# Attention with a sparse FFN on one core: first tile's sixteenth pair turned from attention's own buffer, last output weights and their scale two steps earlier

## The diff under test

The last four pairs of the first tile are transposed when pair 15 is there; that pair is now read from the SBUF buffer `o[:, 0, 0, :]` that attention wrote (window 30's, first tile), and no longer from its DRAM copy, so its load (`last_in`) goes. The last two halves of the output weights are made at steps 241 and 243 (before 243 and 245), and the sum, norm and scale at 244, 245 and 246 (before 246, 247 and 248). In VectorE's list the first DMA unit's low part stands behind the low weights of pairs 8 and 9, before it stood behind those of 8 to 11.

```diff
-        OUT_AT = {w * WIN + (3 if w else 2): w for w in range(WINS - 1)} | {(WINS - 2) * WIN + 5: WINS - 1}
+        OUT_AT = {w * WIN + (3 if w else 2): w for w in range(WINS - 2)} | {(WINS - 2) * WIN + 1: WINS - 2, (WINS - 2) * WIN + 3: WINS - 1}
-        SUM_AT, NORM_AT, SCALE_AT = STEPS - 10, STEPS - 9, STEPS - 8
+        SUM_AT, NORM_AT, SCALE_AT = STEPS - 12, STEPS - 11, STEPS - 10
                 if c == CHUNKS - 1:
-                    pe.wait_ge(last_in, 16)
+                    pe.wait_ge(o_ready, BLK * (WINS - 1))
                 for k in range(CP):
                     q = CP * c + k
-                    mm = nc.tensor.transpose(back[:, k * P:(k + 1) * P], o_of(0, q // PG)[:, q % PG * P:(q % PG + 1) * P], ident[:])
+                    kept = o[:, 0, 0, :] if q == PAIRS - 1 else o_of(0, q // PG)[:, q % PG * P:(q % PG + 1) * P]
+                    mm = nc.tensor.transpose(back[:, k * P:(k + 1) * P], kept, ident[:])
             pool.wait_ge(o_out[0], 16 * (WINS // 2))
-            load_first(0, 1, PAIRS - 1, PAIRS, last_in)
             load_first(1, 1, PG, PAIRS, one_in[1])
                 if s == STEPS:
-                    for p in range(POOL_PAIRS + 1, 3 * PAIRS // 4):
+                    for p in range(POOL_PAIRS + 1, PAIRS // 2 + 2):
                         out_low(p)
                     unit_low(0)
+                    for p in range(PAIRS // 2 + 2, 3 * PAIRS // 4):
+                        out_low(p)
```

More of the change, by code:

```diff
@@ L754, in attention @@
             sem(n) for n in ("woh_ready", "wol_ready", "pool_scaled", "pool_woh", "pool_wol"))
-        first_in, second_in, last_in, back_mm, bh_ready, bl_ready = (
-            sem(n) for n in ("first_in", "second_in", "last_in", "back_mm", "bh_ready", "bl_ready"))
+        first_in, second_in, back_mm, bh_ready, bl_ready = (
+            sem(n) for n in ("first_in", "second_in", "back_mm", "bh_ready", "bl_ready"))
         one_in = [sem(f"one_in{g}") for g in range(G)]
@@ L1067, in _ @@
                     if absorb_at(s):
-                        if u < 5 and new_pair(w) is not None:
+                        if new_pair(w) is not None:
                             absorb(new_pair(w))
```

## The computation

```python
# x: (2, 1024, 512); 32 heads, q_nope 128, q_rope 64, v 128, q rank 192, kv rank 64; causal
xn = layernorm(x)
q = rms_norm(xn @ wq_a.T, q_norm_w) @ wq_b.T          # split in q_nope, q_pe (rotated)
kv = xn @ wkv_a.T                                     # split in kv_c, k_pe (rotated)
kv_up = rms_norm(kv_c, kv_norm_w) @ wkv_b.T           # k_nope, v
probs = softmax(causal((q_nope @ k_nope.T + q_pe @ k_pe.T) * scale))
attn = (probs @ v).reshape(b, s, 32 * 128) @ wo.T
x4 = silu(x1) * x2                                    # x1, x2 = split(xn @ w12.T + b12)
out = x + attn + x4 @ w3.T + b3
```

## The kernel as it stood

| what | value |
|---|---|
| time, median of 3 | 1350.32 us (1345.74 to 1350.7) |
| profiled execution | 1346.2 us, span 1344.3 us |
| TensorE busy | 1251.6 us, 93% |
| VectorE, ScalarE, GpSimd busy | 79%, 72%, 64% |
| granted TensorE clock, 1155 to 1160 us | 0.87 |
| granted TensorE clock, 1160 to 1165 us | 0.50 |
| granted TensorE clock, 1175 to 1195 us | 1.00 |
| one DMA transpose of a unit, issue to landing | 6.6 us median, 4.3 to 10.3 |

### One profiled run, no edit

One profiled execution on the slowest core, in us unless ns is written; L12 is line 12 of the kernel. 1 busy time (PEld: TensorE's weight loads), 2 busy tenths in 40 slices (PEclk: granted clock), 3 DMA queues, 4 the chain that ended last, 5 costly groups with the idle time before them and its releaser, 6 DMA issues.

```text
span 1344.3 us, 32849 instructions
## 1 busy us (share of the span) xinstructions
PE 1251.6 (93%) x12984; PEld 816.6 (61%) x12984; DVE 1056.1 (79%) x1639; ACT 968.4 (72%) x1708; POOL 856.6 (64%) x849
## 2 busy tenths in 40 slices
PE   4999996999999999999999999999999998799997
PEld 2555543666667676676767667676766666444443
DVE  5765525899999999999999999999999999732221
ACT  5655625888888888898888889888888988421210
POOL 0124406788788787887878887797888887412221
PEclk9999998999999999999999999999999999899999
DMA  7122016799999989999889999999898999899994
GB/s 280 32 100 66 24 63 141 121 187 179 171 177 163 176 161 178 179 172 176 164 169 155 184 179 172 186 158 182 159 174 166 165 171 192 194 247 233 244 242 95
DMA packets 560649, 221.05 MB, mean 164 GB/s; under 512 B 504753, under 2 KB 540081, under 8 KB 559601
## 3 DMA queue, kind: packets, MB, share of 16 engines
q1 hardware_dynamic: 549072, 191.42, 74.8%
q0 software_dynamic: 11424, 27.54, 8.0%
HBM read 52.17 MB, written 25.17 MB: 58 GB/s over the span
## 4 chain that ended last, share of the span: by engine, by line
PE 39%; DVE 22%; ACT 9%; issue 8%; DMA 4%; POOL 2%; ACTq 0%; DVEq 0%; POOLq 0%
DVE shift_sb L1265 8%; DVE prob_hl_sb L1271 8%; PE proj L938 6%; DMA prob_t_sb<-prob_hl_sb 3%; ACT prob_hl_sb L1092 3%; PE score_long L952 3%; PE flip L965 3%; PE score_long L1034 3%; PE score_long L953 3%; PE score_long L1036 3%; PE score_long L954 3%; PE score_long L1035 3%; PE acc L984 2%; PE acc L986 2%; DVE ptl_short_sb L1277 2%
## 5 line engine op out<-in xcount | busy, mean ns | idle before, releaser
L1271 DVE TENSOR_TENSOR prob_hl_sb<-prob_long_sb,prob_hl_sb 128x1024 f16<-128x1024 f32 (+3 forms) x256 | 358.9, 1402 | 0.0
L1265 DVE TENSOR_REDUCE shift_sb<-score_long 128x1 f32<-128x1024 f32 (+3 forms) x256 | 259.8, 1015 | 33.4 <-PE score_long L955 33.3
L1084 ACT ACTIVATE prob_long_sb<-score_long,shift_sb 128x1024 f32<-128x1024 f32 (+3 forms) x256 | 244.8, 956 | 54.2 <-DVE shift_sb L1265 53.4
L1092 ACT ACTIVATE prob_hl_sb<-prob_long_sb 128x1024 f16<-128x1024 f32 (+3 forms) x256 | 230.6, 901 | 1.6 <-DMA prob_t_sb<-prob_hl_sb 1.6
L1206 POOL TENSOR_TENSOR qf_res<-qf_res,cosT_res 64x512 f32<-64x512 f32 x124 | 190.1, 1533 | 8.5
L1210 POOL TENSOR_TENSOR qf_res<-qf_res,rot_res 64x512 f32<-64x512 f32 x124 | 184.2, 1486 | 9.5
L952 PE MATMUL score_long<-key_hi_res,qh_res 128*128 128x512 f16 (+3 forms) x512 | 176.5, 345 | 3.7 <-PEq L47 3.3
L986 PE MATMUL acc<-ch_res,prob_t_sb 128*128 128x65 f16 x1664 | 177.6, 193 | 0.0
L985 PE MATMUL acc<-cl_res,prob_t_sb 128*128 128x64 f16 x1664 | 177.3, 192 | 0.0
L984 PE MATMUL acc<-ch_res,prob_t_sb 128*128 128x65 f16 x1664 | 177.3, 194 | 0.0
L1192 POOL TENSOR_TENSOR ql_res<-qf_res,qh_res 128x512 f16<-128x512 f32 x124 | 141.3, 1159 | 54.4 <-ACT qh_res L1104 54.2
(11 more groups left out here) (257 smaller groups left out, 3245.2 us busy)
## 6 DMA issues: line engine op xcount, KB each, us to landing
rot_res<-qf_res POOLq DMA_DIRECT2D x256, 64.0 KB, 3.2
kept_o<-o_sb SPq DMA_DIRECT2D x32, 512.0 KB, 4.1
wo_sb<-wo SPq DMA_DIRECT2D x16, 512.0 KB, 4.6
prob_t_sb<-prob_hl_sb SPq DMA_TRANSPOSE x286, 4.6
x_sb<-x SPq DMA_DIRECT2D x4, 1024.0 KB, 7.0
y_sb<-x SPq DMA_DIRECT2D x16, 256.0 KB, 3.4
kept_y<-y_sb SPq DMA_DIRECT2D x16, 256.0 KB, 2.0
key_hi_res<-kept_o SPq DMA_DIRECT2D x8, 512.0 KB, 6.8
```

Source lines behind the costliest of these rows:

```text
L1084: nc.scalar.activation(prob[kind][:, s % 2, 0:width(s, kind)], score_of(s, kind), ACT.Exp, bias=shift[:, s % (2 * WIN), kind:kind + 1], sc ...
L1092: nc.scalar.activation(prob_hl[:, s % NHL, 0:n], prob[LONG][:, s % 2, 0:n], ACT.Copy).then_inc(hi_ready, 1)
L1265: nc.vector.tensor_reduce(shift[:, s % (2 * WIN), kind:kind + 1], score_of(s, kind), AX.X, ALU.min).then_inc(shift_ready[kind], 1)
L1271: nc.vector.tensor_tensor(prob_hl[:, s % NHL, n:2 * n], prob[LONG][:, s % 2, 0:n], prob_hl[:, s % NHL, 0:n], ALU.subtract).then_inc(lo_rea ...
```

## Forecast, written ahead of the run

TensorE's list was taken to set the time at the end of attention. Gains of 3.9, 1.8 and up to 4.4 us (10.1 at most), less 1 to 2 for VectorE's list, net 8: 1350.3 - 8 = 1342.3 us, range 1337 to 1348.5.

## On the chip

The edit hardly moved the run time (+0.3%).

The changed kernel takes 1352.78 us, the median of 20 runs (1349.21 to 1358.97), against 1350.19 us before in the same series (20 runs, 1345.17 to 1354.01). The ratio is 1.003, 95% interval 1.0016 to 1.0044 (that of the two medians is 1.0019): slower by 0.3%, where 0.6% faster had been forecast.

The account below looks back on a forecast made before the run.

Parts of the forecast that it names:

- The step that failed: End of attention: GpSimd, which waited 2.6 us for the scale, starts its seven weights that much earlier.
- The load's 3.9 us gone in full: End of attention: TensorE's 3.9 us stop for pair 15's load goes entirely, as window 30's outputs lie in SBUF by then.
- TensorE's 1.8 us for GpSimd's low weight gone: End of attention: TensorE's 1.8 us stop for a low weight goes, as GpSimd starts its weights 2.6 us earlier.
- 4.4 us from the clock: After the load wait: about 21 matmuls at 0.43 us regain up to 4.4 us if the clock holds.
- VectorE's list costs 1 to 2 us: End of attention: the unit put between low weights delays pairs 10 and 11 by 1.2 us; 1 to 2 us in all.
- The strongest way to no gain: End stage: idle spots behind VectorE keep the clock down (4.4 us), transposes land about 3.7 us later; 1350 us.
- A start moved forward moves the end by as much: Output tiles: 15 tiles run at 10.8 us each, so an earlier start should move the end equally.

## Afterwards

### Why the prediction was wrong

**The main cause.** The change moved the norm matmul (over the output weights, it gives their scale) from step 247 to step 245 in TensorE's list. It multiplies with `ones`, a matrix of ones that GpSimd fills only at the end of its query work. TensorE works in order, so it stood still there for 6.3 us, 7.7 us with the lower clock behind it. That used up what the removed load gave back, so that TensorE came to the first output tile 1.65 us later than before, counted from step 241. This was tested in kernels in which every DMA transpose is two plain copies of the same bytes. There the changed kernel took 0.9971 of the kernel before; with only sum, norm and scale put back to their old steps 0.9931 (1340.36 us), with the fill moved ahead of GpSimd's loop 0.9949 (1341.43 us), and with the fill moved later, so that the wait was 11.9 us, 1.0005 (1349.03 us). Each has an interval of 0.002 to 0.003 on either side; the latest and the earliest fill are clearly apart, the fill in its place and ahead of the loop are not.

**The step that failed** is that GpSimd, which waited 2.6 us for the scale, would start its seven weights that much earlier. It read a wait for the scale as slack that an earlier step of the norm would give back, and put the price of the earlier norm to TensorE at nothing. But the scale comes from the norm, and the norm needs an operand out of GpSimd's own list. Before, the fill was done at 1116.2 us and the norm matmul ran at 1118.53, 2.3 us later: that was all the room there was, less than one step of TensorE (2.9 to 4.4 us around there), and the norm moved by two. Even these 2.3 us brought GpSimd nothing. VectorE makes the scale behind its work on the next step's scores, which TensorE delivered behind the stall, so the scale came 7.7 us behind the norm matmul, before 5.3. GpSimd's first weight started 8.2 us after the fill before and 8.3 after, and it waited 2.7 us for the scale still. With the fill moved ahead (and copies) that wait was gone, and GpSimd started 1.1 us sooner than in the kernel before with copies, not 2.6, since making the last weights earlier had put its own list 1.4 us back. The prediction had listed who waits for the scale, and not what the norm waits for; the diff shows no `ones`, but the function that computes the norm begins with a wait for it.

**The load's 3.9 us gone in full: right.** TensorE has no wait at the last turning (the transposes of the first tile's last four pairs), which stands 6.45 us behind step 256 and not 10.6. With copies, the load taken away without the early norm gave 0.9947 and 0.9953 of the kernel before, against 0.9976 with it: 3 to 4 us.

**TensorE's 1.8 us for GpSimd's low weight gone: so it came, for another reason.** GpSimd was not earlier; TensorE was later by the stall. In the kernels with copies that have no early norm the 1.8 us are there again; with the early norm and the fill moved ahead they are gone.

**4.4 us from the clock, for about 21 slow matmuls of the end stage: about half of it.** The clock held at the turning (1.00 in 1160 to 1175 us, where it had been 0.50 at and behind it), but fell again in 1175 to 1180 us, so that eight matmuls of the last `first_sums` ran at 0.43 us, against 20 before; 12 fewer at 0.21 us each make 2.5 us, an estimate. Behind the new stall it was granted at 1.2 GHz too, which took some 1.4 us of that away. By the Trainium skill, page "TensorE: Matmul & The Clock Gate", section "Wait — 56ns, not 53.3ns?", matmuls of 512 columns start 426.7 ns apart at 1.2 GHz and 215.7 ns apart at 2.4 GHz; the traces agree with 0.43 and 0.22 us.

**VectorE's list costs 1 to 2 us: right in size, half of it for the reason given.** TensorE waits 4.1 us in three places for VectorE's low weights in the kernel after, where it waited 2.1 us before. Of the 2.0 us more, 0.9 stand at pair 10, whose low weight is behind the DMA unit that the change put ahead of it. The other 1.1 us stand one chunk earlier: behind the stall GpSimd and VectorE meet in other places, and the last low part of a long tile (640 columns) took VectorE 3.40 us, against 0.81 before, where it was GpSimd's multiplication beside it that took longer (2.92 us, the other six 1.6 to 2.4). The Trainium skill, page "GPSIMD Engine Reference", section "1. Specifications", says that GpSimd shares its SBUF interfaces with VectorE, with contention for VectorE instructions that have two SBUF inputs; these subtractions have two, and the trace agrees in that one of the two engines was slow each time; what decides which one was not tried.

**The strongest way to no gain named 1350 us, near what was measured, for other reasons.** Idle spots behind VectorE would keep the clock down, and the DMA transposes would feed the tiles as late as before. The clock was in part down again. But the loss was made before the tiles, at the norm: from the first tile on TensorE waited 5.6 us for units, 5.2 before. So the nearness is luck.

**A start moved forward moves the end by as much: held here within 1 us, with an exception.** After, the first tile starts 5.6 us later and the last store is issued 6.6 us later than before. But in the kernel with copies and only the own buffer, the tiles started 3.0 us sooner, counted from step 241, than in the one with VectorE's list changed too, and the time was the same, as they then waited 5.6 us for their units, against 0.8.

**What stays open.** With copies, the changed kernel equals the kernel before (0.9971 against 0.9976, intervals of 0.002 on each side); with the true transposes it is slower by 0.3%. The two differ by 0.0035 in the ratios, 1.7 us in the medians, about as much as their intervals together allow. Two things go that way in the traces: with copies the kernel before waited 5.8 us for the load where the true kernel waited 3.9, so there was 1.9 us more to win, and the early norm cost 6.3 us from step 241 to step 256, against 7.5. No variant was run with the true transposes, so that the stall makes the 0.3% there is carried over from the copies and from the trace, and what part the transposes themselves play was not tried. Nor was it tried how much is won by moving the norm by one step only, or with the fill ahead of the loop in the true kernel.

### What to carry to other kernels

Before a step is moved ahead in an in-order list, look up every operand of the moved instruction, constants too, and when its producer finishes: the room is the gap between the two in the trace, here 2.3 us. A wait seen at a consumer says that the producer is late, not that the producer can be early. And two waits of one engine can stand in for each other: in the kernels with copies the early norm cost next to nothing with the load kept (0.9983 against 0.9976), and 3 to 5 us with the load gone, so a change made of two parts should be timed with each part alone.

### What was not expected of the hardware

A fill of 0.20 us held TensorE for 6.3 us by its place in another engine's list. One and the same subtraction of 640 columns on VectorE took 0.81 us in the kernel before and 3.40 us after, with GpSimd at work beside it both times. Ten profiled executions, those of before and after and of the eight test kernels, which have the same TensorE list up to step 241, reached that step between 1095.7 and 1102.9 us, a spread larger than the whole effect; only stretches counted from a common step, and ratios over many runs, could be compared.
